# Splitting the residual addition of a non-local block between ScalarE and GpSimd

## What was changed

ScalarE copies the convolution from PSUM into a new SBUF tile `conv` and adds the bias on the way, at ticks 13 and 16, after the rounding and the exponentials of the tick. GpSimd adds `conv` and the residual in SBUF, also at ticks 13 and 16, between its rest of that tick and the next. VectorE no longer takes part. TensorE's second convolution waits for ScalarE's copy, and the store still waits for both additions.

```diff
+        conv = sb("conv", [P, KC, COLS])
...
+            def output(n, s, k):
+
+                slot = s % RES
+                if k == 0:
+                    pool.wait_ge(res_loaded[slot], 16 * ((STEPS // RES) * n + s // RES + 1))
+                pool.wait_ge(conv_copied, KC * (STEPS * n + s) + k + 1)
+                nc.gpsimd.tensor_tensor(res[:, slot, k, :], conv[:, k, :], res[:, slot, k, :],
+                                        ALU.add).then_inc(out_ready, 1)
...
+                    if t - 1 in T_OUT and not first:
+                        output(n if s else n - 1, (s - 1) % STEPS, T_OUT.index(t - 1))
...
             run(step)
+            for k in range(KC):
+                output(IMAGES - 1, STEPS - 1, k)
...
                         if k:
-                            pe.wait_ge(out_ready, KC * (g_step - 1) + k)
+                            pe.wait_ge(conv_copied, KC * (g_step - 1) + k)
                         convolve(k, g_step, ps_o)
...
+            def copy_conv(n, s, k, src):
+
+                done = KC * (STEPS * n + s)
+                if done:
+                    act.wait_ge(out_ready, done - KC + k + 1)
+                act.wait_ge(conv_ready, done + k + 1)
+                nc.scalar.activation(conv[:, k, :], src[:, 0:COLS], ACT.Identity,
+                                     bias=b4c[:, k:k + 1]).then_inc(conv_copied, 1)
...
+                    if t - 1 in T_OUT and not first:
+                        copy_conv(n if s else n - 1, (s - 1) % STEPS, T_OUT.index(t - 1), ps_o)
                     if t == T_STORE and not first:
                         store(n if s else n - 1, (s - 1) % STEPS)
...
+            for k in range(KC):
+                copy_conv(IMAGES - 1, STEPS - 1, k, ps_t[:, k, :])
...
-                dve.wait_ge(conv_ready, KC * (STEPS * n + s) + k + 1)
-                nc.vector.scalar_tensor_tensor(out=res[:, slot, k, :], in0=src[:, 0:COLS], scalar=b4c[:, k:k + 1],
-                                               in1=res[:, slot, k, :], op0=ALU.add, op1=ALU.add).then_inc(out_ready, 1)
...
-                    if t - 1 in T_OUT and not first:
-                        output(pn, ps_, T_OUT.index(t - 1), ps_o)
```

More of the change, by code:

```diff
@@ L165, in nonlocal_block @@
         conv_ready = sem("conv_ready")
+        conv_copied = sem("conv_copied")
         theta_summed = sem("theta_summed")
@@ L757, in step @@
                 proj = proj_chunks(s, last)
-                pn, ps_ = (n, s - 1) if s else (n - 1, STEPS - 1)
                 for t in range(BLOCKS):
@@ L792, in _ @@
             rest_of_y(IMAGES * STEPS, STEPS - 1)
-            for k in range(KC):
-                output(IMAGES - 1, STEPS - 1, k, ps_t[:, k, :])
 def kernel(x, L0_conv_w1, L0_conv_b1, L0_conv_w2, L0_conv_b2, L0_conv_w3, L0_conv_b3, L0_conv_w4, L0_conv_b4):
```

## The computation

```python
x_theta = conv1x1(x, w1, b1).reshape(B, -1, C_MID)   # C_MID = 128
x_phi   = conv1x1(x, w2, b2).reshape(B, C_MID, -1)
x_g     = conv1x1(x, w3, b3).reshape(B, -1, C_MID)
att = softmax(einsum('bnc,bcm->bnm', x_theta, x_phi), axis=-1)   # 2304 x 2304
y   = einsum('bnm,bmc->bnc', att, x_g).reshape(B, C_MID, H, W)
return x + conv1x1(y, w4, b4)
```

## Where the time went without the edit

| | |
|---|---|
| time, median of three | 1453.92 us (1453.73 to 1453.95) |
| profiled execution, its own time | 1454.7 us, span 1452.9 us |
| granted TensorE clock, mean | 0.993 |
| TensorE busy | 1385.7 us, 95% |
| VectorE busy | 1167.9 us, 80% |
| ScalarE busy | 993.4 us, 68% |
| GpSimd busy | 712.1 us, 49% |
| chain that ended last, by engine | TensorE 56%, VectorE 40% |

### One profiled run, no edit

How to read it: one execution, slowest core, us unless ns; L and a number is a source line. 1 busy time by engine, 2 the same in 40 slices (tenths; PEclk the granted TensorE clock), 3 DMA queues, 4 the chain that set the end, 5 groups by cost and what they waited for, 6 DMA issues and landing times.

```text
span 1452.9 us, 26049 instructions
## 1 busy us (share of the span) xinstructions
PE 1385.7 (95%) x8496; PEld 1342.1 (92%) x8496; DVE 1167.9 (80%) x3439; ACT 993.4 (68%) x2888; POOL 712.1 (49%) x1123
## 2 busy tenths in 40 slices
PE   7899999999999999999999999999999999999997
PEld 7799998999899998999989999999999999998996
DVE  5867898778987788777888778887788877888885
ACT  3666767667676777676767667676667766677675
POOL 3455545554545545555465544655446554463333
PEclk9899999999999999999999999999999999999999
DMA  3232223422233222322332223223332333222321
GB/s 96 63 113 77 66 57 85 121 66 68 66 101 95 66 75 70 108 77 68 83 82 86 79 74 88 77 79 85 80 85 66 88 90 81 81 57 78 85 62 59
DMA packets 78119, 115.68 MB, mean 80 GB/s; under 512 B 15264, under 2 KB 53408, under 8 KB 77984
## 3 DMA queue, kind: packets, MB, share of 16 engines
q1 hardware_dynamic: 63968, 94.69, 25.0%
q10 hardware_dynamic: 14016, 19.34, 3.7%
HBM read 38.47 MB, written 18.87 MB: 39 GB/s over the span
## 4 chain that ended last, share of the span: by engine, by line
PE 56%; DVE 40%; issue 1%; SPq 1%; DMA 1%; ACT 0%; POOL 0%; DVEq 0%; ACTq 0%
DVE prob L683 14%; DVE quads L714 13%; PE ps_t L501 8%; PE ps_s L384 8%; PE ps_s L382 7%; PE ps_s L383 7%; DVE pt_lo L705 7%; PE ps_y L382 6%; PE ps_y L384 6%; PE ps_y L383 6%; PE ps_s L390 4%; DVE y_lo L696 3%; DVE phi_hi L673 1%; PE ps_o L433 1%; SPq L254 1%
## 5 line engine op out<-in xcount | busy, mean ns | idle before, releaser
L354 POOL TENSOR_TENSOR pt_lo<-prob,pt_hi 128x128 fp32r<-128x128 f32 x864 | 398.3, 466 | 569.8 <-ACT pt_hi L635 569.6
L683 DVE TENSOR_SCALAR_CACHE_REDUCE prob<-ps_s 128x384 f32<-128x384 f32 x864 | 456.8, 549 | 161.1 <-PE ps_s L384 116.0
L630 ACT ACTIVATE pt_hi<-ps_t 128x256 fp32r<-128x256 f32 x864 | 331.8, 384 | 344.2 <-PE ps_t L501 342.8
L569 ACT ACTIVATE prob<-prob,neg_max 128x768 f32<-128x768 f32 x432 | 404.2, 936 | 52.3 <-DVE neg_max L688 52.3
L705 DVE TENSOR_TENSOR pt_lo<-ps_t,pt_hi 128x256 fp32r<-128x256 f32 x864 | 355.7, 415 | 44.8 <-ACT pt_hi L630 44.4
L501 PE MATMUL ps_t<-ident,prob 128*128 128x128 f32 x1728 | 345.1, 281 | 37.5 <-DVE pt_lo L705 37.5
L501 PEld LDWEIGHTS ps_t<-ident,prob 128*128 128x128 f32 x1728 | 317.3, 199 | 57.3 <-DVE pt_lo L705 56.1
L382 PE MATMUL ps_y<-pt_hi,g_hi 128*128 128x384 f32 x864 | 364.8, 422 | 2.9 <-ACT y_t L575 2.8
L382 PE MATMUL ps_s<-phi_hi,th_hi 128*128 128x384 f32 x864 | 301.7, 349 | 3.8 <-DVE prob L683 3.2
L384 PE MATMUL ps_s<-phi_hi,th_lo 128*128 128x384 f32 x864 | 294.3, 341 | 0.0
L384 PE MATMUL ps_y<-pt_hi,g_lo 128*128 128x384 f32 x864 | 293.5, 340 | 0.0
(11 more groups left out here) (88 smaller groups left out, 1451.0 us busy)
## 6 DMA issues: line engine op xcount, KB each, us to landing
prob<-quads SPq DMA_DIRECT2D x768, 72.0 KB, 2.0
xc<-x SPq DMA_DIRECT2D x48, 384.0 KB, 3.8
res<-x SPq DMA_DIRECT2D x48, 384.0 KB, 3.3
out<-res ACTq DMA_DIRECT2D x47, 384.0 KB, 2.8
out<-res ACTq DMA_DIRECT2D x2, 192.0 KB, 1.9
b_row<-b ACTq DMA_DIRECT2D x1, 192.0 KB, 7.4
w<-w1t ACTq DMA_DIRECT2D x1, 128.0 KB, 4.4
wf<-w2t SPq DMA_DIRECT2D x1, 128.0 KB, 4.2
```

What stands on the lines that cost most here:

```text
L354: nc.gpsimd.tensor_tensor(pt0(pt_lo, slot), turned_block(s, key), pt0(pt_hi, slot).bitcast(F32), ALU.subtract).then_inc(lo0_ready, 1)
L569: nc.scalar.activation(prob[:, s % 2, q, cols], prob[:, s % 2, q, cols], ACT.Exp, bias=neg_max[:, s % 2, q:q + 1], accum_out=part_sum[:, s ...
L630: nc.scalar.activation(pt_hi[:, slot, MID:COLS], ps_t[:, t % SLOTS, 0:COLS - MID], ACT.Copy).then_inc(hi_ready, 1)
L683: nc.vector.tensor_scalar(prob[:, s % 2, q, part * UNIT:(part + 1) * UNIT], ps_s[:, u % SLOTS, 0:UNIT], 1.0, None, ALU.mult, ALU.max, accu ...
```

## Timing with the edit

The edit cost 1.8% of the run time.

The changed kernel takes 1480.16 us (1478.65 to 1481.98), the kernel before 1453.93 us: a ratio of 1.018, interval 1.0163 to 1.0198. It is slower by 26.2 us, where 7.6 us more and a range up to 1467.5 us had been forecast.

The account below looks back on a forecast made before the run. TensorE, busy 95% of the span, was taken to set the pace. The terms 8.5 (step 5) + 1.4 (tail) - 2 (step 4) = 7.9 us on 1453.9 gave about 1461.5 us, range 1456 to 1467.5.

Parts of the forecast that it names:

- the forecast's term for step 4: Step 4, seven times: VectorE's removed addition gains at most 4 us, counted as 2 us because GpSimd's additions can slow VectorE's splits.
- the delay in step 5: End of step 5: GpSimd's last rest comes later, so TensorE loses about 1.2 us, seven times: 8.5 us.
- VectorE's 58 us: 96 additions of 0.608 us taken off VectorE, some 58 us; little of it was said to lie on the path.
- 0.4 to 0.7 us to spare: Steps other than 5: the last rest comes about 1 us later, but TensorE has this estimated time to spare after it.
- VectorE's relief in step 4: Step 4, seven times: an addition leaves a VectorE queue that TensorE waits for, at most 0.6 us each, or 4 us.
- GpSimd's addition in step 4: Step 4: GpSimd's additions land beside VectorE's splits and can slow them, so 2 us of gain is counted.
- The tail: Very end: the last output goes through 0.58 + 2 x 1.02 instead of 2 x 0.61 us, costing 1.4 us.

## Afterwards

### Why the prediction was wrong

The main cause of the 26 us is step 4 of each image, where VectorE and GpSimd split the projections of the next image into a rounded part and a rest (`phi_hi`, `phi_lo`): +15.1 us over seven images. Of these, 7.1 us come from GpSimd's added addition, which holds up a cast of VectorE that TensorE waits behind, and 8.0 us from TensorE's clock, which stood at 1.2 GHz for some 3 us in each of these steps. The second cause is step 5, +9.7 us. With all 96 additions cut to one column, and ScalarE's copies left in, the kernel took 1463.1 us instead of 1480.2. The step that failed is the forecast's term for step 4, a net gain of 2 us; the direction was right by the delay in step 5.

- **TensorE sets the pace and most of VectorE's 58 us are off the path: right.** Steps 1, 2 and 3 kept their mean lengths to 0.02 us, though both additions of each left VectorE. GpSimd's last rest was said to come 1 us late there too, against 0.4 to 0.7 us to spare, and this was left out of the sum; in step 3 VectorE waited for it 1.75 us instead of 1.07, and TensorE lost nothing.
- **In step 5 the added addition delays GpSimd's last rest of the step (`pt_lo`), which VectorE's next score copies wait for, at 1.2 us per image, 8.5 us in all: right, slightly low.** It cost 1.39 us per image, 9.7 us, which is what the two delays named for it add up to (1.0 for the addition, 0.4 for ScalarE's copy). The order on GpSimd is worth 0.96 us of it: with the tick-16 addition behind the last rest, step 5 took 27.17 us instead of 28.13. A 1 us addition put into the kernel before at this place, with all else untouched, made the same 1.0 us. The other 0.42 us stays with the copies of ScalarE and the addition of tick 13; no run separates the two. TensorE's new wait was for a score copy of VectorE (1.06 us) and not, as forecast, in front of its next transposes.
- **VectorE's relief in step 4, one addition less in front of what TensorE waits for, brings up to 0.6 us per image, 2 us net of GpSimd's interference: wrong; it brings nothing, and this is the step that failed.** The relief was priced as if the instructions behind it kept their durations. VectorE's old addition (0.60 us, one input in PSUM) ran beside GpSimd's split of phi (`phi_lo`, 1.02 us) without loss. With it gone, the next cast, from SBUF to SBUF, moved up under that split and took 1.06 us instead of 0.54. It ended 0.22 us behind the split, as it had before, so VectorE went on no earlier. With the additions cut to one column, step 4 was 31.07 us, the same as before.
- **GpSimd's addition in step 4 may eat part of the gain, counted at 2 us: right in kind, too small.** It met the second cast, 0.35 us before and 1.15 after. TensorE's wait in front of tick 16 went from 0.76 to 1.56 us. Clock aside, step 4 grew from 31.08 to 32.09 us, 1.0 us per image or 7 us. Of this, 0.8 went when the tick-13 addition was cut (31.28 us with the clock held), and the last 0.2 only when the one of tick 16 was cut too. The Trainium skill, page "SBUF — State Buffer", section "SBUF: two separate sides", has a rule for this: VectorE and GpSimd share one pair of ports that one instruction holds for its whole length while the other blocks, where VectorE's instruction is in one of its two-port modes, or has two inputs in SBUF while GpSimd's reads SBUF. The trace agrees: the cast of 1.15 us ended some 0.2 us behind GpSimd's addition, which ended at 738.98, and the cast of 1.06 us as far behind GpSimd's split. VectorE's mode is not in the trace.
- **TensorE's clock was not in the sum at all: missed, at 8.0 us.** It was at 1.2 GHz for about 3 us around the end of step 4, in seven images of seven after the change and in none of the traced run before. 19 filler matmuls of no use, put into TensorE's two waits there, kept it at 2.4 GHz and brought step 4 from 33.2 to 32.1 us: 1.15 us per image, 8 us in all. With fillers no step 4 of two traced runs had a fall, 14 in all, so TensorE's idle time there is part of the cause. How long the waits are does not decide alone. With waits of 1.56 and 1.00 us the clock fell in seven images of seven with the change, and in four of seven when only step 5 had been reordered. With the 0.76 and 1.00 us of the kernel before, it fell in none of seven there, in one when only step 5 was made 1 us longer, in four with the tick-13 addition of step 4 cut to one column, and in two with all additions cut. The Trainium skill, page "TensorE: Matmul & The Clock Gate", section "What's actually happening", ties the clock to how busy TensorE has been recently, and the filler runs agree. What picks the images that fall, beyond the idle time, stays open. Where step 4 lies in time is the reading left, argued from these counts and not tested by itself. So the 8.0 us are what the clock cost in this kernel, and not a price of the longer wait.
- **The tail costs 1.4 us: right.** From the last turn of y to the end, 6.9 us became 8.4. Prologue and last image gave back more than that, with fewer stretches at 1.2 GHz in the trace after; all three together came to -0.9 us. That gain had no term in the forecast and is luck.

The account of the traced runs: 7.1 us for VectorE in step 4 (7 x 1.01), 8.0 for the clock, 9.7 for step 5, -0.9 for the rest, 23.9 in all, which is the difference of the profiled spans, 1476.8 - 1452.9. The medians differ by 26.2 us; where the other 2.3 us lie, no trace shows.

### What to carry to other kernels

Before work moves from VectorE to GpSimd, look in the timeline at what VectorE runs at that moment: an instruction that works from SBUF to SBUF can take three times as long beside a GpSimd addition (a cast took 1.15 us instead of 0.35). Freeing VectorE of an instruction that reads PSUM may do no more than move the next one, from SBUF to SBUF, into the collision. A new instruction on GpSimd is priced by what stands behind it in program order in its fullest step, and it is cheap to try it behind the result that others wait for. Where TensorE already waits twice in a row (here 0.76 and 1.00 us), a microsecond more, there or elsewhere in the loop, may also cost its clock, so read the granted clock of that stretch before the sum is made.

### What the runs showed of the hardware

- The same cast of 128x384 from SBUF to SBUF took 0.35 us alone, and 0.54, 1.06 or 1.15 us where a GpSimd instruction from SBUF to SBUF was already running. Each of the three ended some 0.2 us behind that instruction. GpSimd's addition of 1.02 us took 1.30 where it started beside VectorE's subtraction of two SBUF operands.
- Seven steps 4 of seven at 2.4 GHz in a trace do not show that a small change elsewhere leaves the clock alone: with one extra addition on GpSimd in another step and the same waits in step 4, one of seven fell. Each kernel has one traced run, so how often this happens in the others is not shown.
- A GpSimd addition of one column took 0.19 us as a rule (median of 96) and 0.51 at most.
- 19 matmuls without use, 2.3 us of TensorE in each step 4, put where it waited anyway, shortened step 4 by 1.1 us.
